# Summing the four bilinear corners: from VectorE's reduction to accumulated transposes on TensorE

**Trace summary.** The page is one execution under the profiler, slowest core; times in us unless marked ns, Lnnn a source line. Parts: engine busy times, 40 slices in busy tenths (PEclk is TensorE's granted clock), DMA queues, the critical chain, the costliest instruction groups (busy, mean ns, idle before and its releaser), DMA issues. The chain is left out here.

```text
span 29267.0 us, 214604 instructions
## 1 busy us (share of the span) xinstructions
PE 20405.6 (70%) x59196; PEld 8202.6 (28%) x59196; DVE 22890.1 (78%) x12547; ACT 9741.2 (33%) x16393; POOL 20882.6 (71%) x15388
## 2 busy tenths in 40 slices
PE   2356655566556656666887888888888888788887
PEld 1122222222222222222333333333333333333333
DVE  1456655566556656667999999999999999999999
ACT  0000110011001100003555555555555555555555
POOL 0467766676667767776777777777777777777777
PEclk6677877788777877778999999999999999999999
DMA  1333433344334433332222222222222222222222
GB/s 57 89 106 115 130 116 105 107 130 124 105 105 121 129 110 111 110 111 82 77 74 78 74 77 76 76 76 76 76 77 75 77 76 76 76 77 76 76 76 71
DMA packets 1276912, 2673.93 MB, mean 91 GB/s; under 512 B 204656, under 2 KB 665472, under 8 KB 1275904
## 3 DMA queue, kind: packets, MB, share of 16 engines
q1 hardware_dynamic: 833536, 1454.23, 14.9%
q0 software_dynamic: 442368, 1208.55, 14.0%
HBM read 2452.00 MB, written 209.98 MB: 91 GB/s over the span
## 5 line engine op out<-in xcount | busy, mean ns | idle before, releaser
L1529 POOL TENSOR_TENSOR hc<-hc,cs 128x1024 f32<-128x1024 f32 x4096 | 9624.3, 2355 | 3586.8 <-DVE hc L1452 3563.0
L347 POOL DMA_INDIRECT got<-corners_scratch,icur x9216 | 8775.8, 952 | 4655.2 <-issue 3864.7
L1452 DVE TENSOR_TENSOR_SCAN hc<-decay,pB 128x1024 f32<-128x1024 f32 x4096 | 9359.2, 2285 | 133.8 <-issue 0.9
L1226 PE MATMUL pY<-hc,ident 128*128 128x512 f32 x14336 | 7410.8, 662 | 0.0
L1361 ACT ACTIVATE decay<-delta,nega 128x508 f32<-128x508 f32 x8192 | 5112.1, 707 | 1549.8 <-POOL delta L1515 1524.8
L1439 DVE TENSOR_TENSOR pB<-pB,du 128x1024 f32<-128x1024 f32 x4096 | 5044.3, 1232 | 241.1 <-POOL du L1519 107.9
L821 DVE TENSOR_TENSOR got<-got,pW 128x4608 f32<-128x4608 f32 x512 | 2534.1, 4950 | 2690.3 <-DMA got<-corners_scratch,icur 2681.2
L478 PE MATMUL pC<-st,wc 128*64 128x512 f32 x18432 | 4397.2, 620 | 0.0
L456 PE MATMUL pT<-ident,sampled 128*128 128x128 f32 x4608 | 968.1, 383 | 4685.8 <-DVE sampled L829 4685.8
L829 DVE TENSOR_REDUCE sampled<-got 128x1152 f32<-128x4608 f32 x512 | 4112.7, 8033 | 73.6 <-issue 15.3
L1226 PEld LDWEIGHTS pY<-hc,ident 128*128 128x128 f32 x14336 | 3103.1, 216 | 3578.2 <-issue 3364.9
(11 more groups left out here) (157 smaller groups left out, 12640.6 us busy)
## 6 DMA issues: line engine op xcount, KB each, us to landing
cs<-crows_scratch SPq DMA_DIRECT2D x2048, 512.0 KB, 3.6
got<-corners_scratch,icur POOLq DMA_INDIRECT x9216, 2.8
xs<-x SPq DMA_DIRECT2D x128, 512.0 KB, 6.2
corners_scratch<-xn SPq DMA_DIRECT2D x128, 512.0 KB
corners_scratch<-xn SPq DMA_DIRECT2D x128, 508.0 KB
xc<-x SPq DMA_DIRECT2D x128, 256.0 KB, 2.9
x_scratch<-yo SPq DMA_DIRECT2D x128, 256.0 KB, 3.0
xin<-x_scratch SPq DMA_DIRECT2D x128, 256.0 KB, 4.2
```

The source lines that it names most:

```text
L347: pool.indirect_dma_start(out=got[:, n % 2, gk, :], out_offset=None, in_=table, in_offset=bass.IndirectOffsetOnAxis(ap=icur[:, n * GK + gk ...
L1226: last = nc.tensor.matmul(pY[:, h, :], ident[:, :], hc[:, buf, h, n * TOK:(n + 1) * TOK], start=False, stop=(j == PAIRS - 1 and n == terms ...
L1452: nc.vector.tensor_tensor_scan(hc[:, buf, h, :], decay[:, j % DECAYS, h, :, :, :].rearrange("p n s w -> p (n s w)"), pB[:, 1 - held if h = ...
L1529: pool.tensor_tensor(hc[:, buf, h, :], hc[:, buf, h, :], cs[:, j % CS, :], ALU.mult).then_inc(s_mc if added else s_hc, 1)
```

**Starting point.**

| what | us |
|---|---|
| median of 3 runs (lowest to highest) | 29273.21 (29272.66 to 29277.74) |
| time of the profiled execution | 29268.7 |
| its span | 29267.0 |
| TensorE busy | 20405.6 (70%) |
| VectorE busy | 22890.1 (78%) |
| ScalarE busy | 9741.2 (33%) |
| GpSimd busy | 20882.6 (71%) |
| first and last issue of a gather | 942.6 and 13435.5 |

**Computes.**

```python
x = x + _L0_conv_ref(_gn(x), ...)     # deformable convolution, 2 groups of 64 channels
x = x + _L1_conv_ref(_gn(x), ...)     # two selective-scan (Mamba) blocks over sequences of 256
...
# in the convolution, for each group, pixel and each of the 9 taps:
out = wa[..., None] * gather(y0i, x0i) + wb[..., None] * gather(y1i, x0i) \
    + wc[..., None] * gather(y0i, x1i) + wd[..., None] * gather(y1i, x1i)
sampled = out
s = sampled.reshape(B, H, W, Kin)                       # Kin = 9 taps * 64 channels
s = _conv_same(s, dw_w[g], dw_b[g], groups=Kin)         # 3x3 depthwise
s = _conv_same(s, pw_w[g], pw_b[g])                     # pointwise, Kin -> 64
```

**Modification.** VectorE writes the weighted corners to a new buffer `weighted` (4 corners x 1152 values, one buffer, where `sampled` had two of 1152), corner by corner, and no longer reduces. TensorE transposes each block of each corner, 36 blocks a column, and the four corners of a block are accumulated in the same place of PSUM. GpSimd is now signalled after the multiplication. VectorE waits for the transposes of column c - 1 before it multiplies column c; before, its reduction waited for those of column c - 2. Some buffers that are used only at the start now lie in `weighted`, and `iloc` lies in `wnext`.

```diff
-        sampled = sb("sampled", [P, 2, GK * CG])
+        weighted = sb("weighted", [P, 4, GK * CG])
+        wpw = weighted[:, 0, 0:TILES * CG].rearrange("p (t c) -> p t c", c=CG)
...
+        iloc = wnext[:, :, :].rearrange("p k c -> p (k c)")[:, 0:2 * NK].bitcast(I32).rearrange("p (k a) -> p k a", a=2)
...
-                        wait_apart(pool, s_smp, W * b + COLS * i + n - 1 + FREE)
+                        wait_apart(pool, s_wt, W * b + COLS * i + n - 1 + FREE)
...
-                    pe.wait_ge(s_smp, W * b + col + 1 + FREE)
+                    pe.wait_ge(s_wt, W * b + col + 1 + FREE)
                     pe.wait_ge(s_E, W * b + col)
                     for t in range(TILES):
-                        last = nc.tensor.transpose(pT[:, t // 4, t % 4 * P:(t % 4 + 1) * P],
-                                                   sampled[:, n % 2, t * P:(t + 1) * P], ident[:, :])
+                        for corner in range(4):
+                            last = nc.tensor.matmul(pT[:, t // 4, t % 4 * P:(t % 4 + 1) * P],
+                                                    weighted[:, corner, t * P:(t + 1) * P],
+                                                    ident[:, :], start=(t % 4 == 0 and corner == 0),
+                                                    stop=(corner == 3 and t in (3, 7, TILES - 1)), is_transpose=True)
                     last.then_inc(s_T, 1)
...
             def take_weights(half):
                 part = slice(half * NK // 2, (half + 1) * NK // 2)
+                dve.drain()
                 v.tensor_copy(pW[:, 0:NK // 2, :], wnext[:, part, :])
...
                     dve.wait_ge(s_g[n % 4], 16 * GK * (W // 4 * b + COLS // 4 * i + n // 4 + 1))
-                    corners_of = got[:, par, :, :].rearrange("p k (c e) -> p (k c) e", c=4)
-                    v.tensor_tensor(corners_of, corners_of,
-                                    pW[:, n % HALF * GK:(n % HALF + 1) * GK, :].rearrange("p k c -> p (k c)").unsqueeze(2)
-                                    .to_broadcast([P, 4 * GK, CG]), ALU.mult)
-                    dve.drain()
-                    if not (first and n < 2):
-                        dve.wait_ge(s_T, W * b + COLS * i + n - 1)
-                    else:
-                        dve.wait_ge(s_T, W * b)
-                    v.tensor_reduce(out=sampled[:, par, :].rearrange("p (k c) -> p k c", c=CG),
-                                    in_=got[:, par, :, :].rearrange("p k (s c) -> p k c s", s=4),
-                                    axis=mybir.AxisListType.X, op=ALU.add).then_inc(s_smp, 1)
+                    if not (isinstance(b, int) and b == 0 and first and n == 0):
+                        dve.wait_ge(s_T, W * b + COLS * i + n)
+                    v.tensor_tensor(weighted[:, :, :].rearrange("p c (k e) -> p k c e", e=CG),
+                                    got[:, par, :, :].rearrange("p k (c e) -> p k c e", c=4),
+                                    pW[:, n % HALF * GK:(n % HALF + 1) * GK, :].unsqueeze(3)
+                                    .to_broadcast([P, GK, 4, CG]), ALU.mult).then_inc(s_wt, 1)
```

More of the change, by code:

```diff
@@ L62, in deformable_conv_layer @@
         boff = sb("boff", [P, 1])
-        wpw = sb("wpw", [P, TILES, CG])
         wdw = sb("wdw", [P, TILES, TAPS])
@@ L72, in deformable_conv_layer @@
         zero = sb("zero", [P, ENTRY])
-        ibase = sb("ibase", [P, COLS, GK, 2], I32)
         base0 = sb("base0", [P, NK, 2])
         advance = sb("advance", [P, NK, 2])
-        itbl = sb("itbl", [P, NK], I32)
         tblbase = sb("tblbase", [P, NK])
@@ L98, in deformable_conv_layer @@
         upper = sb("upper", [P, NK, 2])
-        iloc = sb("iloc", [P, NK, 2], I32)
         itmp = sb("itmp", [P, NK])
@@ L104, in deformable_conv_layer @@
         got = sb("got", [P, 2, GK, ENTRY])
-        sampled = sb("sampled", [P, 2, GK * CG])
+        weighted = sb("weighted", [P, 4, GK * CG])
+        wpw = weighted[:, 0, 0:TILES * CG].rearrange("p (t c) -> p t c", c=CG)
+        ibase = weighted[:, 1, 0:2 * NK].bitcast(I32).rearrange("p (c k a) -> p c k a", k=GK, a=2)
+        itbl = weighted[:, 2, 0:NK].bitcast(I32)
+        iloc = wnext[:, :, :].rearrange("p k c -> p (k c)")[:, 0:2 * NK].bitcast(I32).rearrange("p (k a) -> p k a", a=2)
         st = sb("st", [P, 2, TILES, HALF + 2, H + 2])
@@ L137, in deformable_conv_layer @@
         s_g = [sem(f"s_gathered{n}") for n in range(4)]
-        s_smp = sem("s_sampled")
-        s_T = sem("s_samples_transposed")
+        s_wt = sem("s_corners_weighted")
+        s_T = sem("s_corners_summed")
         s_E = sem("s_samples_copied")
@@ L218, in _ @@
                 load(boff[at:at + OFFS, :], b_off.rearrange("a o -> o a"))
-            load(wpw[:, :, :], w_pw)
+            load(wpw, w_pw)
             load(wdw[:, :, :], w_dw)
@@ L281, in image @@
                 if b > 0:
-                    sp.wait_ge(s_smp, W * b + FREE)
+                    sp.wait_ge(s_wt, W * b + FREE)
                 def turn(i, j, first, prepare):
@@ L331, in _ @@
                               channel_multiplier=1).then_inc(s_pool, 1)
-                pool.iota(itbl[:, :].rearrange("p (c k) -> p c k", k=GK)[:, :, g * TAPS:(g + 1) * TAPS],
+                pool.iota(itbl.rearrange("p (c k) -> p c k", k=GK)[:, :, g * TAPS:(g + 1) * TAPS],
                           pattern=[[0, COLS], [0, TAPS]], base=g * H * WT + 1,
@@ L669, in _ @@
             dve.wait_ge(s_pool, POOLED)
-            v.tensor_copy(base0[:, :, :], ibase[:, :, :, :].rearrange("p c k a -> p (c k) a"))
-            v.tensor_copy(tblbase[:, :], itbl[:, :])
+            v.tensor_copy(base0[:, :, :], ibase.rearrange("p c k a -> p (c k) a"))
+            v.tensor_copy(tblbase[:, :], itbl)
             dve.wait_ge(s_w, LOADS)
             for tap in range(TAPS):
-                v.tensor_tensor(wc[:, tap, :, :], wpw[:, :, :],
+                v.tensor_tensor(wc[:, tap, :, :], wpw,
                                 wdw[:, :, tap:tap + 1].to_broadcast([P, TILES, CG]), ALU.mult)
@@ L693, in locate @@
                 dve.drain()
-                v.tensor_copy(iloc[:, :, :], loc[:, :, :])
+                v.tensor_copy(iloc, loc[:, :, :])
                 v.tensor_tensor(base[:, :, :], base[:, :, :], advance[:, :, :], ALU.add)
                 dve.drain()
-                v.tensor_copy(flo[:, :, :], iloc[:, :, :])
+                v.tensor_copy(flo[:, :, :], iloc)
                 dve.drain()
@@ L813, in _ @@
             take_weights(0)
-            dve.sem_inc(s_smp, FREE)
+            dve.sem_inc(s_wt, FREE)
             def image(b, last_image):
```

**Forecast.** GpSimd's gather issue was taken to bound the sampling (11520 us of 12493); of some 970 us of holes 800 could be won, about 610 expected: 29273 - 610 = 28663 us, range 28450 to 28920.

**Effect.** Change in run time: -2.5%.

| what | before | after |
|---|---|---|
| median, us (lowest to highest) | 29274.39 (29272.66 to 29277.74) | 28527.22 (28524.47 to 28532.0) |
| ratio, 95% interval | 1 | 0.9745 (0.9734 to 0.9757) |
| span of the profiled execution, us | 29267.0 | 28522.7 |
| GpSimd's waits for VectorE ahead of gathers, us | 790.5 | 35.6 |
| VectorE busy, us | 22890.1 | 18802.5 |

The changed kernel is 747 us faster, 2.55%. The line of the gathers in the trace after answers to the earlier trace rows: durations, first and last start, and then the idle time of GpSimd ahead of them with what ended it.

A forecast was written before the change was run, and what follows sets the result against it.

The forecast's parts named there:

- GpSimd's rate is the floor: Sampling: GpSimd issues a gather every 1.25 us, 22.5 us a column; 9216 gathers take 11520 us, untouched by the change.
- Some 970 us of holes: Idle time among the gathers: about 170 us between images stay, some 800 us can be won.
- The holes come from VectorE's statistics: While a next image is prepared, statistics wait for raw transposes behind a convolution part; transposes start 29.4 us apart, against 22.5.
- The timeline that the prediction rested on: Profile rows of the kernel before, around 4499.72 to 4529.11 us, where the next column holds GpSimd for 9.49 us.
- its subtraction: Over the whole sampling: the gathers' spread of 12493 us against 11520 us of issue, leaving some 970 us of holes.
- The ring: VectorE and TensorE, preparing a next image: 8 us of reduction out, 3.6 to 6.5 us of transposes in; net 1.5 to 4.4 less.
- Three quarters of the 800 us: Share of the winnable holes expected back over the whole kernel, about 610 us.
- a signal to GpSimd 8 us earlier: After each column's multiplication GpSimd is signalled 8 us earlier; named in the prediction without a gain of its own.
- One buffer costs little: The 4.95 us multiplication fits under the convolution part; TensorE's work stays under 22.5 us a column on the mean.
- The other side: Slow transposes, in series with multiplication in every column, lose 1 us a column: 29785 us; chance of slower 0.04.

**Why the prediction came out right, and where it was off.**

The main cause: GpSimd's issue of gathers (1.25 us each, 22.5 us a column) bounds the sampling, and before the change it stood 790 us in all for VectorE; the change takes an 8 us reduction from between the arrival of a column and both signals, to GpSimd and to TensorE, and 36 us of those waits are left. That is the 747 us (29274.39 to 28527.22 us).

The gathers of an image fall into two halves of 1152. During the first, the measuring half, TensorE transposes raw columns of the next image and VectorE takes their statistics; during the second, the normalising half, VectorE normalises them. The last image prepares nothing.

**GpSimd's rate is the floor, and the change does not touch it: right.** The forecast was 800 issues in 1000 us. After the change the last image runs at the same 800, and a half image of 1152 gathers takes 1441 us where nothing holds it.

**Some 970 us of holes, of which 170 stay between images and 800 can be won: close.** The gathers' stretch shrank by 736 us. The three pauses between images are 60 us each after the change, 180 us in all, and the normalising halves keep 14 us each over the floor, where issues of GpSimd are lengthened beside the normalisation on VectorE.

**The holes come from VectorE's statistics, which wait for raw transposes behind a convolution part: right for one half of each image, and taken for the whole.** With the kernel before changed only so that TensorE does the raw transposes ahead of the convolution part, the measuring halves fell from 1580 to 1440 us, with every reduction still there, and the kernel took 28821.77 us, 454 us less. But this mechanism does not exist in the normalising halves, which stayed at 1544 of 1554 us and held 300 of the 747 us. There VectorE stands some 23 us for a load of raw columns, seven times a half; the multiplication and the reduction of the column that had gathered meanwhile come behind it, and GpSimd stands about 13 us each time. The timeline that the prediction rested on was all of a measuring half, and this step failed by never looking at the other. That its 800 us held the normalising halves too is owed to its subtraction, which took all holes together, and not to the mechanism.

**The ring loses 1.5 to 4.4 us net: right.** The ring is the round of VectorE and TensorE in a measuring half: statistics, work on the corners, their transposes, a convolution part, raw transposes, and the next statistics. From one column's transposes to the next it went from 29.4 to 27.3 us, 2.1 less. The 36 transposes took 6.29 us there, against 1.20 to 2.18 us for nine: 4.1 to 5.1 us more where 3.6 to 6.5 were forecast.

**Three quarters of the 800 us come back, 610 us: the mis-sized term.** The change gave 747 us, 93%. The forecast gave no working for the quarter that it left (and three quarters of 800 are 600). It worked out how much shorter the ring gets, but not what a signal to GpSimd 8 us earlier is worth. In the stretch where the ring takes 27.3 us after the change GpSimd is not held at all. With the earlier signal alone (the buffer released after the multiplication, reductions of 7.7 us kept ahead of the transposes) the kernel took 28902.95 us, 368 us less than before; with the other part alone (no sum ahead of the transposes, the buffer released only after 8.9 us of reductions) 28820.82 us, 455 us less. Together they bring the measuring halves to the floor, and in the normalising halves they add up.

**One buffer costs little: right.** The multiplication waits 166.6 us in all for the transposes of the column before, 5.67 us at one place behind a late load, but no wait of GpSimd for VectorE is over 1.1 us.

**The other side, transposes and multiplication in series with 1 us a column lost: did not come.** With 9 transposes a column instead of 36 (three corners left out) the kernel took 28516.63 us, 10.6 us less than the changed one, so the moved sum is all but free.

**A rival that the forecast had not priced, TensorE's clock, is excluded.** The change raises the granted clock from 0.849 to 0.891 over the span. With 9 transposes it was 0.857, and the time was no longer. With the sum's work back on VectorE behind the multiplication, the clock was 0.888 and the time 294 us longer. Neither the gain nor its size goes with the clock.

**Whether the sum had to leave VectorE.** Mostly not. With reductions of 7.7 us a column left on VectorE ahead of the transposes (a stand-in for the sum, their result unused), the early release and the raw transposes moved ahead of the convolution part, the kernel took 28667.71 us: 603 us of gain with VectorE nearly as busy as before (22585 us against 22890). What the changed kernel gains beyond that is mainly in the normalising halves, 1454 against 1493 us, and some 7 us at each pause between images.

What stays open: the load of raw columns that stops VectorE for 23 us was not moved. SyncE issues it in the order of its program, behind four writes of the table and a store, whose rows last 34.69 and 31.85 us in the trace after; in a measuring half the row of the same store lasts 0.36 us.

```profile
2574.57 34.69 SPq L256 DMA_DIRECT2D corners_scratch<-xn  x4
2609.30 31.85 SPq L266 DMA_DIRECT2D x_scratch<-yo  x1
...
2641.53 1.03 SPq L231 DMA_DIRECT2D xs<-x  x2
```

That an earlier load would free the normalising halves in the same way is argued from this only; it was not tried.

**What to carry to other kernels.**

Find the engine that sets the rate, take its free pace from a stretch where nothing holds it, and list what holds it in every kind of stretch, not in one: here two halves of the same loop had two different causes. For work on another engine that is ahead of a release, ask two things apart: when does the buffer come free, and how long is that engine busy before it can serve the next; each was worth a part here, and where the rate of the bounding engine is reached the parts stop adding up. And before work is moved to another engine, see whether the order of the waits is the trouble: moving one call of four transposes gave 454 of the 747 us.

**What the runs showed of the hardware that was not expected.**

- An operation of VectorE with both inputs in SBUF holds up GpSimd's issue of an indirect DMA that starts during it: 3.36 and 2.33 us instead of 0.95, ending 0.8 us after the operation. With 7.7 us of such work a column the kernel was 5% slower (30768.7 against 29293.04 us). The kernel before has it too, on a small scale: an issue beside an operation of its normalisation took 1.63 us. The multiplication, with one input in PSUM, and the reduction, with one input, do not do it: with 7.7 us of reductions a column the issues kept their mean of 952 ns. The Trainium skill, "GPSIMD Engine Reference", section 8, says that GpSimd shares its SBUF interfaces with VectorE and contends with its instructions in a 2-port mode or with two SBUF inputs; the second of these is what this trace shows.
- The layout moves cost between two operations of VectorE and hardly changes their sum: with the corners apart, multiplication 4.95 us and reduction 8.03 us; with the four corners of a value side by side (written in steps of 16 bytes, read as neighbours) 8.49 and 4.95 us.
